# A graph attention layer on one core: engine queues in another order, one-hot rows by matmul, residual rows made first

**Profile.** How to read it: one execution, slowest core, us unless ns; L and a number is a source line. 1 busy time by engine, 2 the same in 40 slices (tenths; PEclk the granted TensorE clock), 3 DMA queues, 4 the chain that set the end, 5 groups by cost and what they waited for, 6 DMA issues and landing times.

```text
span 3264.9 us, 55297 instructions
## 1 busy us (share of the span) xinstructions
PE 2346.1 (72%) x12375; PEld 1667.2 (51%) x12375; DVE 2194.0 (67%) x4911; ACT 1649.8 (51%) x4831; POOL 1673.9 (51%) x1674
## 2 busy tenths in 40 slices
PE   3555555555777877878787787877878777787876
PEld 2332332233555655556555565655556555565654
DVE  4222222226887788777887777878778787787875
ACT  0111111114666666666666566666666666566664
POOL 0000000006766666666666666666666666666663
PEclk9777777777888888888888888888888888888888
DMA  2223223227777676766766767676676766767687
GB/s 81 94 100 106 94 100 106 96 98 215 230 211 207 203 212 202 206 206 201 212 202 205 207 202 210 202 210 203 204 207 204 213 200 202 208 205 212 200 188 142
DMA packets 300607, 588.18 MB, mean 180 GB/s; under 512 B 73205, under 2 KB 182369, under 8 KB 300545
## 3 DMA queue, kind: packets, MB, share of 16 engines
q0 software_dynamic: 132000, 432.64, 46.2%
q1 hardware_dynamic: 141937, 110.42, 11.2%
q10 hardware_dynamic: 26656, 44.96, 3.7%
HBM read 486.15 MB, written 103.45 MB: 181 GB/s over the span
## 4 chain that ended last, share of the span: by engine, by line
PE 57%; DVE 18%; issue 12%; DMA 6%; ACT 3%; DVEq 1%; POOL 1%; ACTq 0%; SPq 0%; POOLq 0%
PE bank L680 24%; PE bank L655 12%; PE bank L599 7%; DMA kv<-x 4%; PE bank L641 3%; DVE prod L1141 3%; PE bank L603 3%; PE bank L696 2%; PE bank L627 2%; PE bank L589 2%; PE bank L697 1%; DVE kv L1083 1%; DVE xs L1172 1%; DVE score L1148 1%; DVE kv L1223 1%
## 5 line engine op out<-in xcount | busy, mean ns | idle before, releaser
L543 POOL DMA_INDIRECT kv<-kv_rows,src_l x1650 | 1668.3, 1011 | 1563.8 <-DMA src_l<-src_pad 744.1
L680 PE MATMUL bank<-kv,onehot 128*128 128x264 f32 x3240 | 814.6, 393 | 33.8 <-DVE kv L1233 29.5
L655 PE MATMUL bank<-qs,onehotT 128*128 128x256 bf16 x4923 | 805.1, 311 | 3.2 <-DVE prod L1141 3.2
L1141 DVE TENSOR_TENSOR prod<-kv,bank 128x512 f32<-128x512 f32 x872 | 554.5, 645 | 375.8 <-PE bank L655 374.3
L680 PEld LDWEIGHTS bank<-kv,onehot 128*128 128x128 f32 x3240 | 582.7, 190 | 141.3 <-issue 38.3
L655 PEld LDWEIGHTS bank<-qs,onehotT 128*128 128x128 bf16 x4923 | 543.9, 112 | 184.4 <-issue 9.5
L838 ACT ACTIVATE onehot<-nu_p,u 128x128 f32<-128x128 f32 x1620 | 513.9, 387 | 0.0
L1148 DVE TENSOR_REDUCE score<-prod 128x32 f32<-128x1024 f32 (+1 forms) x436 | 501.3, 1150 | 11.3
L1223 DVE TENSOR_TENSOR kv<-kv 128x1024 f32<-128x1024 f32 (+1 forms) x432 | 488.0, 1149 | 16.3 <-DMA z_first<-sum_rows 16.3
L1079 DVE TENSOR_TENSOR kv<-bank,bq_w 128x512 f32<-128x512 f32 x49 | 33.9, 692 | 502.3 <-PE bank L603 502.3
L627 PE MATMUL bank<-ident,mlc 128*8 128x128 f32 x220 | 64.4, 396 | 367.7 <-ACT mlc L823 367.7
(11 more groups left out here) (191 smaller groups left out, 2475.0 us busy)
## 6 DMA issues: line engine op xcount, KB each, us to landing
kv<-kv_rows,src_l POOLq DMA_INDIRECT x1650, 3.8
kv_rows<-kv ACTq DMA_DIRECT2D x49, 512.0 KB, 2.8
qs<-q_rows SPq DMA_DIRECT2D x111, 192.0 KB, 2.5
q_rows<-kv ACTq DMA_DIRECT2D x49, 384.0 KB, 4.1
sum_rows<-acc SPq DMA_DIRECT2D x108, 132.0 KB
result<-yy SPq DMA_DIRECT2D x110, 128.0 KB
last_rows<-yy SPq DMA_DIRECT2D x110, 128.0 KB
xr<-res_rows SPq DMA_DIRECT2D x108, 128.0 KB, 3.5
```

Source lines behind the costliest of these rows:

```text
L543: pool.indirect_dma_start(out=kv[:, c.slot, g, 0:2 * D], out_offset=None, in_=kv_dram, in_offset=bass.IndirectOffsetOnAxis(ap=src_l[:, c.s ...
L655: last = nc.tensor.matmul(ps_q[(k.slot * NQ + q) % 3][:, (g - g0) * D:(g - g0 + 1) * D], onehotT[:, k.slot, g], qs[:, k.slot, part], start ...
L680: last = nc.tensor.matmul(ps_agg[:, 0:WC], onehot[:, g], kv[:, c.slot, g, D:D + WC], start=(g == 0), stop=(g == G - 1))
L1141: v.tensor_tensor(prod[:, q // 2 % 2, g0 % 4:g0 % 4 + gn], kv[:, k.slot, g0:g0 + gn, 0:D], ps_q[(k.slot * NQ + q) % 3][:, 0:gn * D].rearra ...
```

**Starting point.**

| what | value |
|---|---|
| time, median of 3 | 3265.3 us (3262.07 to 3271.51) |
| the profiled execution, its span | 3266.66 us, 3264.9 us |
| mean granted TensorE clock | 0.844 of full |
| PE busy | 2346.1 us (72%) |
| DVE busy | 2194.0 us (67%) |
| ACT busy | 1649.8 us (51%) |
| POOL busy | 1673.9 us (51%) |
| DMA | 588.18 MB, mean 180 GB/s |

**Computes.**

```
k, q, v = x @ Wk.T + bk, x @ Wq.T + bq, x @ Wv.T + bv      # (n, 8, 32)
k = einsum('nhd,hde->nhe', k, rel_att); v = einsum('nhd,hde->nhe', v, rel_msg)
score = (q[dst] * k[src]).sum(-1) * rel_pri / sqrt(32)      # per edge and head
attn  = softmax of score over the edges of one dst
agg   = segment_sum(v[src] * attn, dst)
h     = (agg @ Wa.T + ba) * alpha + x * (1 - alpha)         # alpha = sigmoid(skip)
out   = layernorm(x + h)
```

**Change tried.** SyncE no longer stores residual rows; ScalarE does, and VectorE makes them at the start of a tile's work instead of near its end. `onehot` now comes from one matmul for each group of up to four columns (`onehot_unit`, codes times table), copied out by ScalarE with Relu; the table `nu_p` of the Abs rows goes. The transposes of codes and of link masks are parted, and both go to the output bank (`ps_wf`) and not to a one-hot bank. Every engine's order in the loop is new. Some lines are left out below.

```diff
-        CODET = ps_oh[0][:, 2 * P:2 * P + P // 2].bitcast(BF16)[0:KC, :]
+        CODET = ps_wf[:, D:D + P // 2].bitcast(BF16)[0:KC, :]
+        MASKT = ps_wf[0:H, 0:2 * P]
...
-            def store_res(t, base):
-                sp.wait_ge(res_sum, t.done(credit=2))
-                sp.nop(nofuse=True)
-                sp.dma_start(rows2(res_dram, base), res[:, t.par]).then_inc(res_out[t.par], 16)
...
             def codes_T(k):
 
-                pe.wait_ge(ohT_cp, k.plus(-1).at(NT, NT - 1))
+                pe.wait_ge(yy_rdy, k.plus(-4).at())
                 pe.wait_ge(lo_rdy, k.at())
                 pe.nop(nofuse=True)
-                nc.tensor.transpose(CODET, codes[:, :], ident_b[:, :])
+                nc.tensor.transpose(CODET, codes[:, :], ident_b[:, :]).then_inc(code_T, 1)
+
+            def masks_T(k):
+                pe.wait_ge(code_cp, k.at())
                 pe.wait_ge(mlc_rdy, k.at())
                 pe.nop(nofuse=True)
                 for m in range(2):
-                    last = nc.tensor.transpose(ps_oh[0][0:H, m * P:(m + 1) * P], mlc[:, m], ident[:, :])
-                last.then_inc(code_T, 1)
-
-            def onehotT_unit(k, t):
+                    last = nc.tensor.transpose(MASKT[:, m * P:(m + 1) * P], mlc[:, m], ident[:, :])
+                last.then_inc(mask_T, 1)
+
+            def onehot_unit(c, t):
+
+                g0, gn = FOURS[t]
+                if t < 2:
+                    pe.wait_ge(ohT_cp, c.plus(1).at(NT, NT - 1 + t))
+                else:
+                    pe.wait_ge(oh_cp, c.at(NT, t - 1))
+                nc.tensor.matmul(ps_oh[t % 2][:, 0:gn * P], codesT[:, c.slot],
+                                 table_b[:, g0:g0 + gn].rearrange("k g n -> k (g n)"), start=True, stop=True)\
+                    .then_inc(oh_mm, 1)
+
+            def onehotT_unit(k, t, first=False):
 
                 g0, gn = FOURS[t]
                 pe.wait_ge(code_cp, k.at())
-                pe.wait_ge(mlT_cp, k.at())
                 if t >= 2:
                     pe.wait_ge(ohT_cp, k.at(NT, t - 1))
+                elif first:
+                    pe.wait_ge(ohT_cp, k.plus(-1).at(NT, NT - 1 + t))
                 else:
-                    pe.wait_ge(ohT_cp, k.plus(-1).at(NT, NT - 1 + t))
+                    pe.wait_ge(oh_cp, k.plus(-2).at(NT, NT - 1 + t))
                 ps = ps_oh[t % 2]
                 for g in range(g0, g0 + gn):
...
-            def finish_T(p):
+            def finish_T(p, lead):
                 pe.wait_ge(tn_rdy, p.at())
+                pe.wait_ge(mlT_cp, p.plus(lead).at())
...
                     tails_T(c)
                     spread_q(n1, 3)
+                    onehot_unit(c, 0)
                     spread_q(n1, 4)
+                    onehot_unit(c, 1)
                     carries_T(c)
+                    spread_q(n1, 5)
+                    onehot_unit(c, 2)
                     codes_T(n2)
-                    spread_q(n1, 5)
-                    finish_T(p)
+                    onehot_unit(c, 3)
                     spread_q(n1, 6)
+                    masks_T(n2)
                     onehotT_unit(n2, 0)
+                    aggregate(c, 0)
+                    finish_T(p, 3)
+                    onehotT_unit(n2, 1)
+                    spread_q(n1, 7)
+                    aggregate(c, 1)
                     finish_mm(p)
-                    spread_q(n1, 7)
-                    onehotT_unit(n2, 1)
-                    aggregate(c, 0)
                     onehotT_unit(n2, 2)
-                    aggregate(c, 1)
                     onehotT_unit(n2, 3)
                     spread_q(n2, 0)
                     aggregate(c, 2)
                     spread_q(n2, 1)
+                    spread_q(n2, 2)
                     aggregate(c, 3)
-                    spread_q(n2, 2)
-            finish_T(Chunk(n, -1))
+            finish_T(Chunk(n, -1), 2)
...
+            def store_res(t, base):
+                act.wait_ge(res_sum, t.done(credit=2))
+                act.dma_start(rows2(res_dram, base), res[:, t.par]).then_inc(res_out[t.par], 16)
...
                     copy_xT(t.next())
+                    store_res(t, x_here)
                     query_part(t, 0)
                     store_tile(t, kv_here)
...
             def copy_codes(k):
                 act.wait_ge(code_T, k.at())
-                act.wait_ge(ohT_mm, k.plus(-R3).at(NT))
+                act.wait_ge(oh_mm, k.plus(-R3).at(NT))
                 nc.scalar.activation(codesT[:, k.slot], CODET, ACT.Copy).then_inc(code_cp, 1)
+
+            def copy_masks(k):
+                act.wait_ge(mask_T, k.at())
                 act.wait_ge(across_rdy, k.plus(-R3).at())
-                nc.scalar.activation(mlT[:, k.slot], ps_oh[0][0:H, 0:2 * P], ACT.Copy).then_inc(mlT_cp, 1)
-
-            def onehot_rows(c, t):
-
+                nc.scalar.activation(mlT[:, k.slot], MASKT, ACT.Copy).then_inc(mlT_cp, 1)
+
+            def copy_onehot(c, t):
                 g0, gn = FOURS[t]
+                act.wait_ge(oh_mm, c.at(NT, t + 1))
                 act.wait_ge(agg_done, c.plus(-1).at(NT, t + 1))
-                for g in range(g0, g0 + gn):
-                    last = nc.scalar.activation(onehot[:, g], nu_p[:, :], ACT.Abs, scale=-1.0,
-                                                bias=u[:, c.slot, g + 1:g + 2])
-                last.then_inc(oh_abs, 1)
-                act.wait_ge(oh_abs, c.at(NT, t + 1))
-                group = onehot[:, g0:g0 + gn].rearrange("p g k -> p (g k)")
-                nc.scalar.activation(group, group, ACT.Relu, scale=-1.0, bias=ones[:, 0:1]).then_inc(oh_cp, 1)
+                nc.scalar.activation(onehot[:, g0:g0 + gn].rearrange("p g k -> p (g k)"),
+                                     ps_oh[t % 2][:, 0:gn * P], ACT.Relu).then_inc(oh_cp, 1)
...
                     p, n1, n2 = c.plus(-1), c.plus(1), c.plus(2)
+                    edge_codes(n2, c)
                     copy_sums(p)
-                    edge_codes(n2, c)
-                    onehot_rows(c, 0)
+                    copy_onehot(c, 0)
+                    statistics(c.plus(-2), c)
+                    copy_onehot(c, 1)
                     square_high(n2)
                     masks(n2, c)
+                    copy_onehot(c, 2)
+                    weights(c)
+                    copy_codes(n2)
+                    copy_onehot(c, 3)
+                    link_masks(n2)
+                    copy_masks(n2)
+                    copy_onehotT(n2, 0)
                     layer_norm(c.plus(-2))
-                    link_masks(n2)
-                    copy_codes(n2)
-                    onehot_rows(c, 1)
-                    weights(c)
                     copy_tT(p)
-                    copy_onehotT(n2, 0)
-                    onehot_rows(c, 2)
                     copy_onehotT(n2, 1)
-                    statistics(p, c)
-                    onehot_rows(c, 3)
                     copy_onehotT(n2, 2)
                     copy_onehotT(n2, 3)
...
             def add_bias(t):
+                v.wait_ge(x_in[t.par], t.landed())
+                v.wait_ge(res_out[t.par], t.landed())
+                v.scalar_tensor_tensor(out=res[:, t.par], in0=xt[:, t.par], scalar=skc[:, 4:5], in1=bc(ba_w[:, :], 1, 2),
+                                       op0=ALU.mult, op1=ALU.add).then_inc(res_sum, 1)
                 v.wait_ge(kv_mm, t.done(credit=2))
                 v.wait_ge(q_low, t.done())
...
-                v.wait_ge(x_in[t.par], t.landed())
-                v.wait_ge(res_out[t.par], t.landed())
-                v.scalar_tensor_tensor(out=res[:, t.par], in0=xt[:, t.par], scalar=skc[:, 4:5], in1=bc(ba_w[:, :], 1, 2),
-                                       op0=ALU.mult, op1=ALU.add).then_inc(res_sum, 1)
...
                     multiply(n1, 0)
                     backward(c, c)
                     multiply(n1, 1)
+                    squares(n2)
+                    sames(n2)
                     scores(n1, 0)
-                    squares(n2)
+                    across(c, c)
+                    heads_a(n2)
+                    square_low(n2)
+                    multiply(n1, 2)
+                    carried(c)
+                    heads_b(n2, c)
+                    either(c)
+                    first_max(c)
+                    top(c, c)
+                    one_runs(n2)
+                    distance(c, c)
+                    multiply(n1, 3)
+                    scores(n1, 1)
                     norm_a(p)
-                    sames(n2)
+                    weigh(c, 0)
                     norm_b(c)
-                    heads_a(n2)
+                    first_weight(c, c)
                     norm_c(p, c)
-                    across(c, c)
+                    weigh(c, 1)
+                    multiply(n1, 4)
                     rstd_step(old, c, 0)
-                    multiply(n1, 2)
+                    multiply(n1, 5)
                     rstd_step(old, c, 1)
-                    square_low(n2)
```

(50 more changed lines are left out.)

**After the run.** Run time went down by 6.9%.

The changed kernel takes 3040.61 us (median of 4, 3037.27 to 3042.81), before 3267.31 us: a ratio of 0.9306, 95% interval 0.9289 to 0.9323. It is 227 us faster, less than half of what was forecast. The profiled execution spans 3038.7 us at a mean granted clock of 0.852.

What follows compares the result with a forecast made beforehand. Two stages were taken to bound the kernel: the projection's serial loop around x's load, and the main loop's waits and VectorE work. 3265 - 314 (projection) - 205 (loop) = about 2745 us, range 2640 to 2880.

Steps and rivals of the forecast that it cites:

- Projection: Stage before the main loop: residual made first sends x's load one projection earlier; tile 14.4 to 8.0 us, 314 us gained.
- The wait for the link masks: Main loop: TensorE's wait of 3.3 us a chunk for the masks, which the new order was to take away.
- Loop: Main loop: a chunk falls from 22.7 to 20.8 us; 108 times 1.9 us give 205 us.
- what is left is VectorE's 18.1 us with small gaps: Main loop after the change: VectorE's work, a squares wait and gathers near 19.5 us remain; chunk put at 20.8 us.
- The wait for the squares: Main loop: a wait of about 1 us for the squares behind the statistics was expected to remain.
- The one-hot matmuls: Main loop: Abs rows (4.8 us a chunk) and Relu pass give way to four copies and about 1 us more TensorE.
- The way to the slower side: Main loop: engines wait on each other for two output banks, chunk 26 us, kernel near 3310 us; slower given 0.03.

**Why the prediction was wrong.**

**Projection, right in kind, near in size partly by luck.** The prediction said that making the residual row first would send the next load of x about one projection earlier, and counted 49 tiles times 6.4 us, 314 us, with a tile at 8.0 us that TensorE's work nearly fills. With the residual row made first and stored by ScalarE in the old kernel, and nothing else changed, the time fell from 3267.3 to 2938.6 us, by 329. A tile took 7.4 us. Two sizes were off and partly cancelled. The matmuls were taken at their old speed, but the granted clock went from 0.74 to 0.96, and TensorE's work fell from 7.8 to 6.0 us a tile. And TensorE still waits for x, 2.8 us at every second tile (48.2 us in 17 waits over 33.7 tiles), 1.4 us a tile where 0.2 were left.

**The wait for the link masks, right.** The prediction expected TensorE's wait of 3.3 us a chunk for them to go. It went, and VectorE's wait for TensorE's spreads before its products fell from 3.3 to 0.2 us a chunk.

**Loop, wrong, and in its sign.** The prediction put a chunk at 20.8 us where it counted 22.7 before, in the stretch from 1600 to 2400 us, and the gain at 205 us. In that stretch a chunk takes 23.5 us; over the whole loop it went from 23.04 to 23.96 us and the loop lost 100 us. The step that failed is "what is left is VectorE's 18.1 us with small gaps". It added up engines' work, found the largest, and took one wait into account, but did not follow the new order round. VectorE's work is 18.0 us, as said, but its gaps are 5.4 us a chunk and not 2.7: 3.0 for the squares, 1.9 for the output matmuls before the residual, 0.5 for the rest.

**The main cause: the place of the layer norm in ScalarE's queue.** The new order puts VectorE's rstd steps late in its turn, between the products, and leaves the layer norm of chunk c-2, which needs the last of them, ahead of ScalarE's copy of the transposed sums of chunk c-1. That copy feeds TensorE's output matmuls, and behind those in TensorE's fixed order stand the last one-hot and spread matmuls, the last sums, and the transposes for which VectorE's next scans wait. So these parts run one behind the other: 15.4 us of VectorE's turn (scan at 2000.68 to last rstd step at 2016.08, with 3.1 us of waiting for the squares in it), about 1.1 us of ScalarE, and 7.1 us of TensorE's turn to the next scan, 23.6 us together, the length of the chunk. With only the layer norm moved two places back, behind the copy of the transposed sums and the second transposed one-hot copy, the kernel fell from 3040.6 to 2940.9 us: the whole 100 us by which the loop had become longer. In the old kernel ScalarE waited for the last rstd step 1.0 us a chunk; in the new one 5.3 us.

**The wait for the squares, right in kind and mis-sized.** "About 1 us" was forecast for VectorE's wait for the high squares, which stand behind the statistics in ScalarE's queue; it was 3.0 us. ScalarE starts its turn late, as its copy of the sums waits for TensorE's last matmuls, so statistics (1.8 us) and a one-hot copy (0.6 us) ran after, not beside, VectorE's work. Shortening it alone gave little: with only the statistics moved ahead of the copy of the sums the wait fell to 1.9 us and the kernel took 3002.1 us, 39 us less, while ScalarE's wait for the last rstd step and VectorE's for TensorE's spreads grew. With both steps moved it took 2877.5 us.

**The one-hot matmuls, mis-sized but without weight.** About 1 us of TensorE a chunk was forecast; it is 1.8 us (192.3 / 108), for which ScalarE's busy time falls by 5.1 us. ScalarE's steps hold the chunk by where they stand in its queue, not by its load, and no gain in time came with the relief. With these matmuls cut to 16 columns the changed kernel took 3047.6 us, 0.9295 of the old kernel on the same chip, against 0.9306 with them whole: they cost nothing that the cut could give back.

**The way to the slower side, half right.** This rival said that the engines would wait on each other in every chunk for the two output banks, with a chunk of 26 us. Waits on each other came and the chunk grew by 0.9 us, but the moves of single steps show that their order in ScalarE's queue made them; no wait for the output banks was found on the ring.

The Trainium skill, in "PSUM — Partial Sum Buffer", section "Engine vs sequencer instructions", says that ScalarE's and VectorE's queues are strict FIFO and that matmuls start and complete in program order. The trace agrees: the copy of the transposed sums starts at 2016.76 us, behind the layer norm's start at 2016.26 us that had waited 5.33 us, though the transposes that it reads had ended at about 2013.6 us.

What stays open: the forecast loop was 2488 - 205 = 2283 us, 21.1 us a chunk, and the changed one took 2588. With both steps moved it took 2409 us, 22.3 a chunk, so the two moves account for 179 of the missing 305 us and 126 are left. The trace of that kernel shows waits for the squares (1.9 us still), before the residual (1.1 us) and for the sums carried through DRAM (0.4 us), a chunk each, with TensorE's work on most of the chain between them; none of these was taken away on its own there.

**What to carry to other kernels.**

Where queues are ordered by hand, an engine's total work is only a floor: follow each wait round until it comes back to where it began, and see whether a step that waits for another engine's late result can stand behind the steps in its queue that others wait for. A wait's size does not tell its worth: taking 1.1 us a chunk off the wait for the squares was worth 39 us in all, less than a third of 108 times 1.1 us, and moving the layer norm, which takes away 0.8 us a chunk before TensorE's output matmuls, was worth 100. Both waits lay on one ring through three engines; in the first case other waits grew. When a change has two parts, put a price on each: here one gave 329 us and hid that the other cost 102.

**What the runs showed of the hardware.**

Closing gaps on TensorE paid twice in the projection: matmuls of 128x512 in float32 took 778 ns on average before (210.5 us for 328) and 620 ns after, as the granted clock rose from 0.74 to 0.96. One tile of the old kernel shows it: behind a wait of 6.35 us for x the first four such matmuls take 3.62 us, and the next four 1.88 us.

```profile
410.06 1.11 PE L589 MATMUL bank<-ident,kv 128*128 128x128 f32 x4 [6.35 <-DMA kv<-x]
...
410.96 3.62 PE L599 MATMUL bank<-wkv,kv 128*128 128x512 f32 x4
...
415.38 1.88 PE L599 MATMUL bank<-wkv,kv 128*128 128x512 f32 x4
```

In the new kernel they take 1.88 us even behind a wait of 2.71 us for x (378.31 us). The other way round, with both of ScalarE's steps moved, cutting the one-hot matmuls to 16 columns left TensorE with less work and more waits, its mean granted clock was 0.830 against 0.857, and the kernel was not faster but about 0.5% slower (ratios 0.8862 and 0.8818 to the old kernel, each on its own chip). How much of that is the clock and how much the waits was not separated.
